# Second cross attention: the scales of two layer norms, by multiply-adds and one power over all columns on GpSimd

### What is the reference?

```python
x4 = layernorm(x + L1_attn(x))                  # norm before the stage: first pair of columns
x5 = layernorm(x4 + L1_xattn(x4, ctx, ctx))     # norm after it
tok = layer_norm(x5, gamma, beta)               # the next stage norms x5 again
...
def _layernorm(x): (x - mean(x)) * rsqrt(var(x) + 1e-5)
```

### What does the change do?

The variance plus epsilon of the first norm, and the three terms of the later ones, are each made by one multiply-add on the two columns of the aggregate, four instructions of 128x2. One power of 128x8 (128x2 in the first batches, 128x6 in the last ones) gives all of them; the scales are then copied. The second power, the steps between the two powers and their waits are gone. `rstd_ready`, for which VectorE's normalisation waits, is now signalled by the power over all columns.

```diff
@@ tiles
-        half = sb("half", [P, 2, NT])
-        eps = sb("eps", [P, 2, NT])
-        eps_n = sb("eps_n", [P, 2, NT])
+        half = sb("half", [P, 4, NT])
         st = sb("st", [P, 2, NT, 6])
         mv = sb("mv", [P, 2, NT, 2])
-        veps = sb("veps", [P, 2, NT])
-        rstd = sb("rstd", [P, 2, NT])
-        r2 = sb("r2", [P, NT])
-        v5 = sb("v5", [P, NT])
-        v5eps = sb("v5eps", [P, 2, NT])
-        rn = sb("rn", [P, 2, NT])
+        var_eps_n = sb("var_eps_n", [P, 4, NT])
+        rstd_n = sb("rstd_n", [P, 4, NT])
...
@@ GpSimd
             def norm_scale(n, lo, hi):
                 pool.wait_ge(aggr, n + 1)
-                nc.gpsimd.tensor_tensor(veps[:, lo:hi], mv[:, lo:hi, :, 1], eps[:, lo:hi], ALU.add).then_inc(var_eps, 1)
+                pool.sem_inc(seen)
+                terms = ((0, 1.0, EPS), (1, 1 + EPS, EPS * EPS), (1, 1 + EPS / 4, EPS * EPS / 4), (1, 1.0, EPS))
+                for r in range(lo, hi):
+                    of, scale, add = terms[r]
+                    last = nc.gpsimd.tensor_scalar(var_eps_n[:, r], mv[:, of, :, 1], scale, add, ALU.mult, ALU.add)
+                last.then_inc(var_eps, 1)
                 pool.wait_ge(var_eps, n + 1)
-                nc.gpsimd.tensor_tensor(rstd[:, lo:hi], veps[:, lo:hi], half[:, lo:hi], ALU.pow).then_inc(rstd_ready, 1)
+                nc.gpsimd.tensor_tensor(rstd_n[:, lo:hi], var_eps_n[:, lo:hi], half[:, lo:hi], ALU.pow).then_inc(rstd_ready, 1)
 
             def x5_scales(b, n, first):
                 pool.wait_ge(rstd_ready, n + 1)
-                nc.gpsimd.tensor_tensor(r2[:], rstd[:, 1], rstd[:, 1], ALU.mult).then_inc(scale_step, 1)
-                pool.wait_ge(scale_step, b * 4 + 1)
-                nc.gpsimd.tensor_tensor(v5[:], r2[:], mv[:, 1, :, 1], ALU.mult).then_inc(scale_step, 1)
-                pool.wait_ge(scale_step, b * 4 + 2)
-                nc.gpsimd.tensor_tensor(v5eps[:], v5[:].unsqueeze(1).to_broadcast([P, 2, NT]), eps_n[:], ALU.add).then_inc(scale_step, 1)
-                pool.wait_ge(scale_step, b * 4 + 3)
-                nc.gpsimd.tensor_tensor(rn[:], v5eps[:], half[:], ALU.pow).then_inc(scale_step, 1)
-                pool.wait_ge(scale_step, b * 4 + 4)
                 if not first:
                     pool.wait_ge(x5_ready, b)
                     pool.sem_inc(seen)
-                nc.gpsimd.tensor_copy(scale_n[:, 2], rstd[:, 1])
-                nc.gpsimd.tensor_tensor(scale_n[:, 0:2], rn[:], rstd[:, 1].unsqueeze(1).to_broadcast([P, 2, NT]), ALU.mult)\
-                    .then_inc(scale_ready, 1)
+                nc.gpsimd.tensor_copy(scale_n[:], rstd_n[:, 1:4]).then_inc(scale_ready, 1)
...
             def body(b, att, nxt, nxt2, sums, x5):
...
                 if nxt2 or sums:
-                    norm_scale(b + 2, 0 if nxt2 else 1, 2 if sums else 1)
+                    norm_scale(b + 2, 0 if nxt2 else 1, 4 if sums else 1)
...
@@ VectorE
-                    last = nc.vector.tensor_scalar(xn[:, t], res[:, b, t], mv[:, 0, t, 0:1], rstd[:, 0, t:t + 1],
+                    last = nc.vector.tensor_scalar(xn[:, t], res[:, b, t], mv[:, 0, t, 0:1], rstd_n[:, 0, t:t + 1],
```

More of the change, by code:

```diff
@@ L1722, in cross_attention_and_tokens @@
             sem, "xT_ready k_ready kq_ready v_ready max_ready exp_ready pT_ready inv_ready res_ready".split())
-        scale_step, scale_ready, minus_ready, x5_ready, x5_out, fin_out = map(
-            sem, "scale_step scale_ready minus_ready x5_ready x5_out fin_out".split())
+        scale_ready, minus_ready, x5_ready, x5_out, fin_out = map(
+            sem, "scale_ready minus_ready x5_ready x5_out fin_out".split())
         block = ctx.enter_context(nc.Block())
@@ L1793, in body @@
                     keep_residual(b + 2)
[L1795 to L1798, removed]
+            nc.gpsimd.memset(half[:], -0.5).then_inc(set_ready, 1)
             pool.wait_ge(set_ready, 1)
```

### What does the profiler show before the change?

One profiled execution on the slowest core, in us unless ns is written; L12 is line 12 of the kernel. 1 busy time (PEld: TensorE's weight loads), 2 busy tenths in 40 slices (PEclk: granted clock), 3 DMA queues, 4 the chain that ended last, 5 costly groups with the idle time before them and its releaser, 6 DMA issues. The chain is left out here.

```text
span 2282.2 us, 60364 instructions
## 1 busy us (share of the span) xinstructions
PE 2105.3 (92%) x23208; PEld 1528.8 (67%) x23208; DVE 1408.7 (62%) x3173; ACT 1111.9 (49%) x2413; POOL 905.6 (40%) x1345
## 2 busy tenths in 40 slices
PE   8999999999999988889999999999997899569996
PEld 6678888888888865556666666666664777446664
DVE  3388888888888875635556555565554588732221
ACT  2333434343433332157777777777774477412221
POOL 2211111111111100026666676666764477524442
PEclk9999999999999998979999999999998899779998
DMA  7400000000000002300000000000000023403330
GB/s 245 137 3 0 0 0 0 0 0 0 0 0 0 1 1 74 97 2 1 1 1 1 1 1 1 1 1 1 1 1 2 25 86 109 148 16 108 111 111 19
DMA packets 50941, 74.56 MB, mean 33 GB/s; under 512 B 7233, under 2 KB 39574, under 8 KB 50760
## 3 DMA queue, kind: packets, MB, share of 16 engines
q1 hardware_dynamic: 47816, 65.79, 8.8%
q0 software_dynamic: 3072, 8.07, 1.1%
HBM read 52.40 MB, written 20.97 MB: 32 GB/s over the span
## 5 line engine op out<-in xcount | busy, mean ns | idle before, releaser
L425 PE MATMUL B_ps_m<-B_wo,B_oT 128*128 128x256 f32 x1024 | 234.5, 382 | 1.2 <-ACT B_oT L543 1.2
L383 PE MATMUL B_ps_m<-B_xT,B_wq 128*128 128x256 f32 x1024 | 229.2, 382 | 0.8 <-ACT B_xT L530 0.8
L1109 POOL TENSOR_SCALAR_AFFINE_SELECT D_att<-D_att 128x1024 f32<-128x1024 f32 x128 | 140.0, 1093 | 202.7 <-DVE D_att L1549 202.7
L383 PEld LDWEIGHTS B_ps_m<-B_xT,B_wq 128*128 128x128 f32 x1024 | 192.2, 190 | 39.5 <-ACT B_kT_group L519 13.1
L1549 DVE TENSOR_TENSOR D_att<-D_ps_s,D_dexp 128x1024 f32<-128x1024 f32 x128 | 156.8, 1225 | 100.0 <-ACT D_dexp L1363 83.4
L425 PEld LDWEIGHTS B_ps_m<-B_wo,B_oT 128*128 128x128 f32 x1024 | 189.6, 190 | 28.4 <-ACT B_oT L543 1.6
L1115 POOL TENSOR_TENSOR D_orms<-D_oms,D_half 128x32 f32<-128x32 f32 x32 | 173.7, 5429 | 14.0 <-DVE D_oms L1562 14.0
L600 DVE TENSOR_REDUCE B_mx<-B_ps_s 128x8 f32<-128x616 f32 x128 | 101.7, 794 | 104.7 <-PE B_ps_s L403 104.6
L525 ACT ACTIVATE B_qT<-B_ps_m 128x512 f32<-128x512 f32 x128 | 76.4, 597 | 166.2 <-PE B_ps_m L383 166.2
L1211 PE MATMUL D_ps_s<-D_q2T,D_kT 32*128 32x256 f32 x1024 | 148.6, 406 | 0.7 <-DVE D_att L1549 0.7
L1211 PEld LDWEIGHTS D_ps_s<-D_q2T,D_kT 32*128 32x128 f32 x1024 | 91.4, 187 | 69.1 <-issue 61.4
(11 more groups left out here) (320 smaller groups left out, 4599.8 us busy)
## 6 DMA issues: line engine op xcount, KB each, us to landing
A_xT<-in_xT SPq DMA_DIRECT2D x16, 512.0 KB, 4.8
res<-in_x SPq DMA_DIRECT2D x16, 512.0 KB, 4.2
x_d<-res SPq DMA_DIRECT2D x8, 1024.0 KB, 4.6
wi<-in_L_ffn_wi SPq DMA_DIRECT2D x8, 1024.0 KB, 5.0
wo<-in_L_ffn_wo SPq DMA_DIRECT2D x8, 1024.0 KB, 7.4
out<-E_fin SPq DMA_DIRECT2D x7, 1024.0 KB, 7.1
C_wgu<-in_L_ffn_gate_up SPq DMA_DIRECT2D x8, 512.0 KB, 3.6
C_wdn<-in_L_ffn_down_proj SPq DMA_DIRECT2D x8, 256.0 KB, 2.8
```

What stands on the lines that cost most here:

```text
L383: last = nc.tensor.matmul(ps_m[:, bank, i * T:(i + 1) * T], wq[:, k, m * P:(m + 1) * P], xT[:, k], start=k == 0, stop=k == KD - 1)
L425: last = nc.tensor.matmul(ps_m[:, bank, 0:D], oT[:, q, r, t * P:(t + 1) * P], wo[:, r * Q + q], start=q + r == 0, stop=q + r == Q)
L1109: nc.gpsimd.affine_select(out=att[:, n % 2], in_=att[:, n % 2], compare_op=ALU.is_ge, fill=0.0, base=0, pattern=[[0, HT], [1, P]], channel ...
```

### How long did it take before?

| | |
|---|---|
| time, median of 3 runs | 2276.54 us (2275.01 to 2281.23) |
| profiled execution | 2283.97 us, its span 2282.2 us |
| busy over the span | PE 92%, PEld 67%, DVE 62%, ACT 49%, POOL 40% |
| the stage of the change | about 1776 to 1975 us of the span |
| its steady part, 1850 to 1900 us | PE 45.77, PEld 39.49, DVE 40.68, ACT 40.06, POOL 39.53 us busy of 50, granted clock 1.00 |
| POOL, power for rstd, 128x4 | x29, 1013 ns each |
| POOL, second power (rn), 128x4 | x32, 1042 ns each |

### What was predicted before the run?

A new loop through GpSimd to xn would bound each batch: 1.62 + 0.8–1.0 + 0.7–0.95 + 1.64 + 0.2 + 0.72, taken as 5.77 us against 5.61. Loop +4.5, drain -2, sum +2.5: 2279 us, range 2274 to 2288.

### What happened to the run time?

| | before | changed |
|---|---|---|
| first runs, median | 2277.76 us (6 runs, 2275.01 to 2285.95) | 2293.01 us (6 runs, 2286.86 to 2298.30) |
| timed again on another occasion, median | 2282.43 us (11 runs) | 2295.63 us (8 runs) |
| a batch of the steady loop | 5.61 us | 6.02 us |
| from the first start of xn to its last (31 steps) | 178.61 us | 190.30 us |
| from there to the start of the last offsets (the drain) | 15.73 us | 14.23 us |

The account below looks back on a forecast made before the run.

Parts of the forecast that it names:

- the drain: At the stage's end, where nothing hides the scales: about 1 us won on each of two batches, -2 us.
- the way over TensorE: Steady loop of the kernel before: the loop over TensorE, which waits 0.49 us for xn, takes 5.61 us per batch.
- 0.29 us of slack on GpSimd's side: Kernel before, ahead of xn: the power for rstd ends 0.29 us before VectorE begins xn.
- a new loop: Steady batch, xn through statistics, aggregate and GpSimd back to xn: 5.7 to 6.1 us, taken as 5.77, overtaking 5.61.
- eight columns of power: GpSimd's power ahead of xn: an estimated 1.64 us against 1.01, at 158 ns per column.
- the low half is likelier: Of the new loop's 5.7 to 6.1 us, since the residual copy no longer meets the offsets; 5.77 us taken.
- offsets and aggregate: New loop, after the statistics: 0.8 to 1.0 us, from 1.60 less the 0.58 us wait for the scales.
- The four multiply-adds: GpSimd, between aggregate and power: 0.7 to 0.95 us against 0.2, each about 225 ns, pitch 0.15 to 0.24 us.
- the hand-overs: New loop, a term of the sum alongside multiply-adds, power and xn: 0.2 us.
- Its own clear loss: Steady loop at 6.0 us, called the top of its bounds: 28 times 0.4 less 2, kernel at 2286 us.

### Why was the prediction wrong?

The main cause of the outcome: in the changed kernel all four multiply-adds and all eight columns of the power stand between VectorE's aggregate and the signal for which its normalisation xn waits. From the end of the aggregate to the start of xn it was 1.66 us before, of which 0.29 us was slack, and is 2.91 us now: 1.25 us more. From the end of the statistics to the end of the aggregate it was 1.60 us and is 0.75 us now, as VectorE no longer waits there for the scales: 0.85 us less. The difference is the 0.4 us by which a batch grew, from 5.61 to 6.02 us. Where the same instructions were reordered so that only one multiply-add and a power of two columns stand ahead of that signal, the batch fell from 6.02 to 5.6 us and the kernel took 0.9992 (0.9975 to 1.0008) of the time of the kernel before.

Point by point:

- The prediction said that in the kernel before the way over TensorE holds the loop at 5.61 us, with 0.29 us of slack on GpSimd's side. Right: in the reordered kernel the wait for the scales was gone and GpSimd was ready 1.33 us before xn, and the batch stayed at 5.6 us.
- It said that a new loop, from xn over the statistics, the aggregate and GpSimd back to xn, would overtake the old one. Right in kind: xn now starts 0.03 us after the power ends.
- It took 1.64 us for eight columns of power, from 158 ns per column. Measured 1636 ns.
- It bounded the new loop at 5.7 to 6.1 us and then took 5.77, "the low half is likelier". This is the step that failed; measured 6.02. The reason that it gave, that the copy of the residual no longer meets the offsets, bears on one term only, offsets and aggregate, and there it was right: 0.75 us, under its 0.8 to 1.0. Two other terms were too small. The four multiply-adds take 0.95 us from the first start to the last end, the top of its 0.7 to 0.95, as each starts 0.25 us after the one before, though each lasts 0.19; the low half stood on a pitch of 0.15 us, which the trace of before shows for a copy followed by a multiply (1879.33 and 1879.47 us), not for multiply-adds. With one multiply-add less the batch fell by 0.25 us. And the hand-overs, from one instruction's end to the start of the one that waits for it, take 0.32 us (0.20 from the aggregate to GpSimd, 0.09 to the power, 0.03 to xn) and not 0.2: the diff puts a semaphore increment between the wait and the first instruction, which the prediction passed over; put alone into the kernel before, it lengthened that hand-over from 0.08 to 0.18 us.
- The loop adds up, from the changed kernel's timeline, end of xn to end of xn: statistics 1.63, offsets and aggregate 0.75, hand-over 0.20, multiply-adds 0.95, hand-over 0.09, power 1.64, hand-over 0.03, xn 0.74, together 6.03.
- It expected 4.5 us more from the loop (28 batches at 0.16 us) and 2 us less from the drain, the stage's end, where nothing hides the scales: 2.5 us in all. Measured, 31 steps of xn take 11.69 us more and the drain 1.50 us less, 10.2 us in all. The drain was about right; the loop was put at less than half of its size.
- It gave the outcome "within 0.3%" 0.70 and "slower" 0.26, and its range ended at 2288 us. Its own clear loss, 2286 us, took 6.0 us as the top of the loop, though its terms add up to 6.1, which gives about 2288 us. The measured ratio of 1.0061 is, in the middle, 14 us, of which the stage's 10 us are shown; the remaining 4 are within the interval, and what they are is open. The stage's 10.2 us on the 2276.54 us from which the forecast started would be 2286.7 us, inside the range; the kernel before took 2277.76 and 2282.43 us in its later medians.

The spread of the runs comes in large part from outside the stage. In two executions of the changed kernel the stage took 204.53 and 204.55 us, and the spans were 2285.1 and 2292.3 us. Between the first two traces the time of the first xn differs by 6.5 us, the changed kernel being the earlier one (1770.36 against 1776.87), so the spans of two single executions (2285.1 and 2282.2 us) differ by 2.9 us only and don't show the loss; the length of the stage shows it.

A page bears on the term that was too small. The Trainium skill, "Perfetto Trace Analysis", section "GPSIMD Engine Instruction", says that a GpSimd instruction's span in a profile is to be treated as unreliable and that such instructions are to be timed by the spacing of their starts. This case agrees: the multiply-adds read 191 ns each and stand 0.25 us apart, and taking one away gave back 0.25 us.

### What carries over to other kernels?

Before widening an instruction, list who waits for its signal. Here the fused power had two readers, and the columns that the tighter one needs had to be in an instruction of their own, issued first; that took the 0.4 us per batch back. Count the instructions ahead of such a signal by their pitch, start to start, taken from instructions of the same kind, and count every bare semaphore increment. And where a loop is held by two chains of nearly equal length, shortening one gives nothing while lengthening the other costs all that exceeds its slack, times the number of rounds; a reason that bears on one term of the sum is no reason to take the low end of the others.

### What did the runs show of the hardware that was not expected?

- Multiply-adds of 128x2 on GpSimd, back to back, start 0.25 us apart although each is shown as 0.19 us long (four of them 0.95 us, three 0.70 us, two 0.45 us).
- A bare semaphore increment on GpSimd between its wait for VectorE's aggregate and its next instruction took 0.10 us: the hand-over was 0.08 us without and 0.18 us with it.
- The same 128x2 multiply of two operands on GpSimd took 715 ns in the median of the kernel before and 196 ns in that kernel with the wider power, in both cases while VectorE ran xn, a pair of instructions of 0.40 us each. When it starts goes with its length. Begun 0.06 us after xn, as in most batches of the kernel before, it ended 0.05 us after xn had. In the kernel before with one semaphore increment added, one trace has both: 0.63 us when begun 0.15 us after xn, 0.19 us when begun 0.28 us after it. Begun 0.32 us after xn, in the kernel with the wide power, it took 0.20 us. Begun up to 0.21 us before xn (two batches of the kernel before) it was stretched too, to 0.99 us. The step ahead of it, a square of 128x2, was not stretched: begun 0.04 us after xn it took its usual 0.20 us.
- The Trainium skill, "SBUF — State Buffer", section "Who interferes with whom", says that the two engines share a pair of ports which, when VectorE's instruction is in a 2-port mode or has two inputs in SBUF, is held for a whole instruction, and that the second one to issue blocks until the first is through. The steps that began just after xn and lasted past its end agree with that; those that began before xn and were stretched, and those that began in the midst of it and were not, don't. In which mode xn's instructions ran, and why the two steps differ, no run here separates.
